# Four graph layers on one core: gate logits from TensorE products in place of a VectorE product and row sum

## The chip, the cores and the metric

The kernel runs on one core of one Trainium2 chip. The metric is the device time of one execution in microseconds (us), from three timed runs; one more execution was profiled. Two clocks of TensorE appear in the records: a granted clock of 1.00 is 2.4 GHz, one of 0.50 is 1.2 GHz, and a mean between them says which share of a stretch ran at either.

## What is computed

A graph has 12,500 nodes with 64 features and 400,000 edges, sorted by destination. Four layers follow each other; each normalises the nodes, clips below zero, gathers the source's row for every edge, weighs it, adds it up by destination, and adds the result to the nodes. The second layer projects the nodes by eight relations first, the third runs two hops and a projection, and the fourth weighs each edge by a gate. The part that matters here is the gate, which depends on nothing but the inputs:

```python
def _L3_gnn_ref(weight, ps_w, review_feat, cj, ci, src, dst):
    feat = weight * cj
    pa = jax.nn.sigmoid(review_feat @ ps_w.T)      # [400000, 64] @ [64, 1]
    msg = pa * feat[src]
    h = jax.ops.segment_sum(msg, dst, num_segments=weight.shape[0])
    return h * ci
```

All arrays are float32. The edge features are 400,000 x 64, 102 MB.

## The kernel before

The edges are worked on in 625 groups of 640 (128 partitions x K = 5). There are five hops (h = 0 to 4: one of the first layer, one of the second, two of the third, one of the fourth). Each hop handles part of the nodes as a dense matrix and the rest by gathering. The gates for hop 4 are computed early, inside hop 1, where all 625 groups are gathered and where the blocks of the dense matrix are built and stored to memory.

The engines run programs of their own, bound by semaphores. `PHASES[1]` sets the loops of hop 1: 3 passes of 5 groups with 2 blocks, then 61 passes of 10 groups with 2 blocks. Slot s % 5 (U = 5) names the buffer of a group. For group s of hop 1:

- TensorE (lines 910 to 920) runs the quads that fall to the group (`quad`, `share`: 32 quads over 10 groups, so 3 or 4 each). A quad is two products of one-hot tiles, 128 x 128 against 128 x 196, into bank 2 or 3 (line 848), with a wait for VectorE's tiles (`hot_ready`) and for ScalarE's copy of the quad before the last (`a_there`). Then `sum_group` waits for `scaled`, makes K = 5 products of `pick` against the gathered rows (line 815) and one with the carry (line 819), and raises `group_done`.
- ScalarE copies each quad out of its bank (`keep_quad`, line 663), scales the five gathered rows (`scale`, line 643), copies the group's sum out (`evacuate`, line 649), waits for the store of the group before and issues its own (line 653). After groups 0 and 5 it does `gates`: it waits for the logits, takes the sigmoid of 128 x 25 values (line 627), issues the load of the next features (line 628), and stores the gates twice.
- VectorE makes the one-hot tiles (`hot_quad`, lines 1131 and 1132, up to 8 quads ahead, `RING`), then `picks`, which waits for the sum of the group before, and, ahead of the tiles of groups 0 and 5, `products`: the 128 x 1,600 features times the weights (line 1048), then the row sum to 25 values (line 1051).
- GpSimd issues five indirect loads a group (line 551), up to five groups ahead.

The feature tile `attr` has one buffer. It holds 25 edges a partition, with the features of an edge along the partition, and it is loaded in 125 turns (IT), one per five groups. Bank 7 serves the projections between the hops (`bank[6 + s % 2]`) and nothing in a hop. Line 830 (`turn_result`) is a product of 128 x 64 or 128 x 128 weights against 64 columns, outside of hop 1; line 875 is a product of one column against one column in the setup. If a check of the inputs (`flag`) fails, all hops take a general path, `general_hop`; this run takes the fast one.

## Time and profile before

| | us |
|---|---|
| median of 3 runs | 13,407.23 (13,406.89 to 13,416.06) |
| the profiled execution, its own time | 13,403.84 |
| its span, first to last instruction | 13,401.7 |
| hop 1 in the span | 2,813 to 7,541 |
| mean granted clock of TensorE | 0.834 |

The page gives, for each engine, the busy time, its share of the span and the instructions; then 40 slices of 335 us each. The tables of waits say which engine stood idle until which other one released it; "issue" is time for which the profile shows no releaser, such as the end of a loop. In a timeline a run of like instructions is one row, with the idle time before it in brackets. PEld is the load of weights, which overlaps products.

### The profile page before, as it was taken

What the parts mean: (1) busy time and instruction counts of PE and PEld (TensorE: products, weight loads), DVE (VectorE), ACT (ScalarE), POOL (GpSimd) and SP (SyncE); (2) the same over time, 40 slices, a digit from 0 to 9 for tenths busy, and PEclk for the clock granted to TensorE, in tenths of its full rate; (3) what the DMA queues carried; (4) which work ended last, traced back from release to release, by engine and by line L of the source; (5) the groups of instructions that cost most, each with busy time, mean ns of one, the idle gap of its engine ahead of it and who ended that gap; (6) DMA issues with size and microseconds to landing.
All of it is one profiled execution on the core that took longest, in us unless ns stands there. A gap on an engine that the chain in (4) does not pass through costs nothing.

```text
span 13401.7 us, 334834 instructions
## 1 busy us (share of the span) xinstructions
PE 9790.3 (73%) x100358; PEld 8079.5 (60%) x100358; DVE 7958.9 (59%) x33887; ACT 3692.1 (28%) x10786; POOL 9056.4 (68%) x9275
## 2 busy tenths in 40 slices
PE   0888888786666666666666577776777668888887
PEld 0566666455555555555555466665676656666665
DVE  3677777566666667666666522222222267777776
ACT  0434434223333333333333200000000022222222
POOL 1677777336666666666666477776777647777776
PEclk9999999667777767777777788888888879999999
DMA  6211111244444444444444688888888811111112
GB/s 168 51 35 35 35 35 35 69 131 132 132 135 135 135 135 135 135 135 133 135 135 131 210 303 309 307 307 285 303 305 310 276 27 31 31 31 31 31 31 46
DMA packets 1141554, 1845.14 MB, mean 138 GB/s; under 512 B 514330, under 2 KB 726423, under 8 KB 1104455
## 3 DMA queue, kind: packets, MB, share of 16 engines
q1 hardware_dynamic: 427962, 1350.65, 27.7%
q0 software_dynamic: 297312, 309.50, 12.1%
q10 hardware_dynamic: 415136, 170.98, 5.3%
q8 instruction: 568, 9.31, 0.3%
q14 instruction: 576, 4.71, 0.1%
HBM read 1324.27 MB, written 542.05 MB: 139 GB/s over the span
## 4 chain that ended last, share of the span: by engine, by line
POOL 39%; PE 22%; issue 18%; ACT 6%; DMA 5%; ACTq 4%; DVE 4%; POOLq 1%; SPq 1%; DVEq 0%
POOL rows L551 39%; PE bank L848 12%; PE bank L815 5%; ACT rows L643 4%; DMA agg<-summed 3%; DMA rows<-table,idx_now 2%; PE bank L819 1%; PE bank L788 1%; PE bank L825 1%; ACT wide L663 1%; ACTq L650 1%; DVE attr L1048 1%; ACTq L653 1%; DMA wide<-agg 1%; ACTq L643 1%
## 5 line engine op out<-in xcount | busy, mean ns | idle before, releaser
L551 POOL DMA_INDIRECT rows<-table,idx_now x9175 | 8972.6, 978 | 4018.8 <-issue 3358.9
L848 PE MATMUL bank<-hot 128*128 128x196 f32 (+1 forms) x16448 | 4199.0, 395 | 395.1 <-ACT wide L663 271.2
L825 PE MATMUL bank<-wide,hs 128*64 128x64 f32 (+1 forms) x60368 | 3479.3, 262 | 385.1 <-issue 197.5
L848 PEld LDWEIGHTS bank<-hot 128*128 128x128 f32 (+1 forms) x16448 | 3098.2, 217 | 803.2 <-DVE hot L1132 300.1
L825 PEld LDWEIGHTS bank<-wide,hs 128*64 128x64 f32 x60368 | 2958.1, 147 | 872.6 <-issue 661.5
L663 ACT COPY wide<-bank 128x392 f32<-128x392 f32 x4928 | 2346.0, 486 | 3906.6 <-PE bank L848 3722.2
L815 PE MATMUL bank<-rows,pick 128*64 128x64 f32 (+1 forms) x18350 | 1609.6, 241 | 2222.6 <-DMA rows<-table,idx_now 1109.5
L815 PEld LDWEIGHTS bank<-rows,pick 128*64 128x64 f32 x18350 | 1380.1, 153 | 2671.5 <-ACT rows L643 1338.5
L1132 DVE TENSOR_SCALAR hot<-iota_row,rec 128x196 f32<-128x196 f32 x6592 | 2665.3, 404 | 0.0
L1131 DVE TENSOR_SCALAR hot<-iota_row,rec 128x128 f32<-128x128 f32 x6592 | 1868.7, 283 | 34.0 <-issue 17.9
L1110 DVE COPY idx_now<-idx_all 128x5 int32 x1835 | 330.4, 180 | 2512.1 <-DMA rows<-table,idx_now 2510.8
L1096 DVE TENSOR_SCALAR carry<-iota_col,carry_at 64x1 f32<-64x1 f32 x1835 | 369.3, 201 | 2078.6 <-PE bank L819 2072.5
L649 ACT COPY summed<-bank 64x64 f32<-64x64 f32 (+1 forms) x1835 | 378.5, 206 | 3998.9 <-PE bank L819 3848.4
L1103 DVE TENSOR_SCALAR pick<-iota_row,off,weight 128x64 f32<-128x64 f32 x4350 | 1079.1, 333 | 0.2
L1128 DVE TENSOR_SCALAR hot<-iota_h,rec 128x196 bf16<-128x196 bf16 x3264 | 933.1, 291 | 1.7 <-issue 0.2
L1127 DVE TENSOR_SCALAR hot<-iota_h,rec 128x128 bf16<-128x128 bf16 x3264 | 898.9, 280 | 57.0 <-issue 53.3
L1106 DVE TENSOR_SCALAR pick<-iota_row,off 128x64 f32<-128x64 f32 x4825 | 877.7, 273 | 1.6 <-issue 1.2
L643 ACT ACTIVATE rows<-rows,weight 128x64 f32<-128x64 f32 x3125 | 813.6, 339 | 0.3 <-DMA rows<-table,idx_now 0.3
L819 PE MATMUL bank<-summed,carry 64*64 64x64 f32 (+1 forms) x3670 | 651.5, 262 | 0.0
L819 PEld LDWEIGHTS bank<-summed,carry 64*64 64x64 f32 x3670 | 379.8, 145 | 142.6
L1048 DVE TENSOR_TENSOR attr<-attr,ps_b 128x1600 f32<-128x1600 f32 x125 | 227.6, 1821 | 166.4 <-issue 166.4
L1051 DVE TENSOR_REDUCE z<-attr 128x25 f32<-128x1600 f32 x125 | 227.7, 1821 | 4.3
(144 smaller groups left out, 1680.2 us busy)
## 6 DMA issues: line engine op xcount, KB each, us to landing
wide<-a_dram SPq DMA_DIRECT2D x896, 896.0 KB
a_dram<-wide SPq DMA_DIRECT2D x128, 1792.0 KB
a_dram<-wide SPq DMA_DIRECT2D x128, 1344.0 KB
rows<-table,idx_now POOLq DMA_INDIRECT x9175
attr<-in_edge_attr ACTq DMA_DIRECT2D x126, 800.0 KB, 5.4
table<-wide SPq DMA_DIRECT2D x49, 512.0 KB, 3.2
agg<-summed ACTq DMA_DIRECT2D x1210, 16.0 KB
table<-hs SPq DMA_DIRECT2D x4, 3136.0 KB, 8.8
```

Source lines behind the costliest of these rows:

```text
L551: pool.indirect_dma_start(out=rows[:, slot, k, 0:D], out_offset=None, in_=table[h], in_offset=bass.IndirectOffsetOnAxis(ap=idx_now[:, slot ...
L643: last = nc.scalar.mul(row, row, weight[:, bass.ds(i * (g * K) + (n * K + k), 1)])
L663: nc.scalar.copy(a_blk[n % 2][:, :, 4 * j:4 * j + 4], build[j % 2][:, 0:4 * NC].rearrange("p (n c) -> p c n", n=4)).then_inc(a_there, 1)
L815: nc.tensor.matmul(acc[s % 2][0:WIN, 0:W], pick[:, k, :], rows[:, slot, k, 0:W], start=(k == 0), stop=False)
L819: nc.tensor.matmul(acc[s % 2][0:WIN, 0:W], carry[:, slot, :], summed[:, (slot - 1) % U, 0:W], start=False, stop=True).then_inc(group_done, 1)
L825: return nc.tensor.matmul(d_acc[b][half, 0:cols], hs[:, c, :], block_c, start=(c < 2), stop=(c >= NC - 2))
L848: last = nc.tensor.matmul(build[j % 2][:, t * KEYS:(t + 1) * KEYS], hot_of[:, j % RING, t, 0:P], hot_of[:, j % RING, t, P:P + KEYS], start ...
L1103: last = nc.vector.tensor_scalar(pick[:, k, :], iota_row[:, 0:WIN], off[:, col], weight[:, col], ALU.is_equal, ALU.mult)
L1127: nc.vector.tensor_scalar(to[:, 0:P], iota_h[:, 0:P], field(1), None, ALU.is_equal)
L1128: last = nc.vector.tensor_scalar(to[:, P:P + KEYS], iota_h[:, :], field(0), None, ALU.is_equal)
L1131: nc.vector.tensor_scalar(to[:, 0:P], iota_row[:, 0:P], field(1), None, ALU.is_equal)
L1132: last = nc.vector.tensor_scalar(to[:, P:P + KEYS], iota_row[:, :], field(0), field(3 if h == 4 else 2), ALU.is_equal, ALU.mult)
```

## The change

The host lays the edge features out anew: the 25 edges that a partition holds in a turn are paired into 13 (`TURNS`), and for each pair the two times 64 features run down the 128 partitions and the 128 edges along the columns. The 26th half is zero and isn't used. The weights become a 128 x 2 block matrix `ps2`. A turn's logits are 13 products on TensorE, each with 128 x 128 features as the stationary operand (64 x 128 in the last) and the 128 x 2 weights (64 x 1 in the last) as the moving one, into 25 columns of bank 7. ScalarE takes its sigmoid from that bank. VectorE's product and row sum go. TensorE runs the 13 products at the start of groups 0 and 5, ahead of the group's quads. In the general path the memory for the sums is cleared after a wait for the table.

```diff
+TURNS = (U * K + 1) // 2
...
-        attr = sb("attr", [P, U, K * D])
-        z25 = sb("z25", [P, U * K])
+        attr = sb("attr", [2 * D, TURNS * P])
...
-        ps_b = sb("ps_b", [P, D])
+        ps2 = sb("ps2", [2 * D, 2])
...
-            sp.dma_start(ps_b[:, :], ps_w.to_broadcast([P, D])).then_inc(loaded, 16)
+            sp.dma_start(ps2[:, :], ps_w).then_inc(loaded, 16)
...
             def gates(i, per, n):
 
-                act.wait_ge(attr_used, i * per + (n + 1))
+                act.wait_ge(logits, i * per + (n + 1))
                 act.sem_inc(paced, 1)
-                nc.scalar.activation(gate25[:, :], z25[:, :], ACT.Sigmoid).then_inc(gate_ready, 1)
-                act.dma_start(attr[:, :, :], attr_d[bass.ds((i * per + (n + 1)) % IT, 1), :, :, :]
-                              .rearrange("a p u f -> (a p) u f")).then_inc(attr_in, 16)
+                nc.scalar.activation(gate25[:, :], bank[7][:, 0:U * K], ACT.Sigmoid).then_inc(gate_ready, 1)
+                act.dma_start(attr[:, :], edge_attr[bass.ds((i * per + (n + 1)) % IT, 1), :, :]
+                              .rearrange("a p f -> (a p) f")).then_inc(attr_in, 16)
...
+            def gate_logits(i, per, n):
+
+                pe.wait_ge(attr_in, i * (16 * per) + 16 * (n + 1))
+                pe.wait_ge(gate_ready, i * per + (n + 1))
+                for m in range(TURNS):
+                    rows_of = slice(0, min(2, U * K - 2 * m) * D)
+                    cols = slice(2 * m, min(2 * m + 2, U * K))
+                    last = nc.tensor.matmul(bank[7][:, cols], attr[rows_of, m * P:(m + 1) * P],
+                                            ps2[rows_of, 0:cols.stop - cols.start], start=True, stop=True)
+                last.then_inc(logits, 1)
...
@@ TensorE, general_hop @@
+                if h == 1:
+                    with pe.Fori(0, IT) as i:
+                        gate_logits(i, 1, 0)
...
@@ TensorE, fast path @@
                                 else:
+                                    if h == 1 and s % U == 0:
+                                        gate_logits(i, g // U, g0 // U + s // U)
                                     for q in share(s, g, QUADS * k):
                                         quad(h, i, k, k0 + q // QUADS, q % QUADS)
...
-            def products(i, per, n):
-                dve.wait_ge(attr_in, i * (16 * per) + 16 * (n + 1))
-                ps = ps_b[:, :].rearrange("p (o f) -> p o f", o=1).to_broadcast([P, U * K, D])
-                features = attr[:, :, :].rearrange("p u (k f) -> p (u k) f", f=D)
-                nc.vector.tensor_tensor(features, features, ps, ALU.mult).then_inc(prod_ready, 1)
-                dve.wait_ge(prod_ready, i * per + (n + 1))
-                dve.wait_ge(gate_ready, i * per + (n + 1))
-                nc.vector.tensor_reduce(z25[:, :], features, AX, ALU.add).then_inc(attr_used, 1)
...
@@ VectorE, general_hop @@
+                dve.wait_ge(table_ready, h + 1)
+                if h == 3:
+                    dve.wait_ge(rec_stored, 16 * (CH + 1 + CHG // 4))
                 nc.vector.memset(wide[:, 0:NC * (D + 1)], 0.0).then_inc(q.zeroed, 1)
-                if h == 1:
-                    with dve.Fori(0, IT) as i:
-                        products(i, 1, 0)
...
@@ VectorE, fast path @@
-                                if h == 1 and s % U == 0:
-                                    products(i, g // U, g0 // U + s // U)
...
+    def by_turn(a):
+
+        cols = np.asarray(a).reshape(IT, U, P, K, D).transpose(0, 1, 3, 4, 2).reshape(IT, U * K, D, P)
+        cols = np.concatenate([cols, np.zeros((IT, 2 * TURNS - U * K, D, P), cols.dtype)], 1)
+        return cols.reshape(IT, TURNS, 2 * D, P).transpose(0, 2, 1, 3).reshape(IT, 2 * D, TURNS * P)
...
-        "edge_attr": edge_attr_64, "edge_w": by_edge(edge_weight), "att": by_edge(edge_weight1),
+        "edge_attr": by_turn(edge_attr_64), "edge_w": by_edge(edge_weight), "att": by_edge(edge_weight1),
```

## Rows read from the trace of the kernel before

**Rows 1.** The page: span, busy time by engine, granted clock by slice

```profile
span 13401.7 us, 334834 instructions
...
PE 9790.3 (73%) x100358; PEld 8079.5 (60%) x100358; DVE 7958.9 (59%) x33887; ACT 3692.1 (28%) x10786; POOL 9056.4 (68%) x9275
...
PEclk9999999667777767777777788888888879999999
```

**Rows 2.** Busy time by stage, hop 1: us, engines, clock, DMA share, GB/s

```profile
2813.00:7541.00 4728.00, 3256.19 (x15647) 2768.94 (x15648) 3301.33 (x13417) 1877.26 (x5909) 3213.19 (x3125) 0.72 0.45 135
```

**Rows 3.** Waits in hop 1, 2,813 to 7,541 us: total, times, longest

```profile
ACT wide L663 <- PE bank L848: 1689.1, 1724, 26.0
...
PE bank L815 <- ACT rows L643: 1104.9, 623, 2.2
...
ACT gate L627 <- DMA agg<-summed: 120.4, 62, 2.4
PE bank L848 <- DVE hot L1132: 98.8, 73, 7.1
...
ACT gate L627 <- issue: 83.9, 60, 1.4
```

**Rows 4.** Timeline of TensorE over one pass of ten groups: start, us, idle before

```profile
3200.02 4.29 PE L848 MATMUL bank<-hot 128*128 128x196 f32 x12 [1.03 <-DVE hot L1132]
3206.08 1.35 PE L815 MATMUL bank<-rows,pick 128*64 128x65 f32 x10 [1.77 <-ACT rows L643]
...
3223.23 1.59 PE L848 MATMUL bank<-hot 128*128 128x196 f32 x8
...
3236.33 0.33 PE L819 MATMUL bank<-summed,carry 64*64 64x65 f32 x2
3236.59 4.08 PE L848 MATMUL bank<-hot 128*128 128x196 f32 x12
3242.43 0.80 PE L815 MATMUL bank<-rows,pick 128*64 128x65 f32 x10 [1.77 <-ACT rows L643]
```

**Rows 5.** Timeline of VectorE ahead of group 0 of the same pass

```profile
3195.31 1.82 DVE L1048 TENSOR_TENSOR attr<-attr,ps_b 128x1600 f32<-128x1600 f32 x1 [2.89 <-issue]
3197.17 1.82 DVE L1051 TENSOR_REDUCE z<-attr 128x25 f32<-128x1600 f32 x1
```

**Rows 6.** The page: the costliest group of VectorE's gate, and the features' loads

```profile
L1048 DVE TENSOR_TENSOR attr<-attr,ps_b 128x1600 f32<-128x1600 f32 x125 | 227.6, 1821 | 166.4 <-issue 166.4
...
attr<-in_edge_attr ACTq DMA_DIRECT2D x126, 800.0 KB, 5.4
```

**Rows 7.** Line 830, one turned result at either clock: ns min/median/max, then timeline

```profile
L830 PE MATMUL bank<-folded,d_t x2: 422/448/474, 8014.4 to 8014.6; 128*128 128x64 f32 x2
...
8014.35 0.69 PE L830 MATMUL bank<-folded,d_t 128*128 128x64 f32 x2
...
L830 PE MATMUL bank<-folded,d_t x2: 276/300/324, 8085.8 to 8085.9; 128*128 128x64 f32 x2
...
8085.78 0.44 PE L830 MATMUL bank<-folded,d_t 128*128 128x64 f32 x2
```

**Rows 8.** Line 875, products of one column, and their timeline

```profile
L875 PE MATMUL bank<-mins,ones x2: 163/164/164, 359.5 to 359.5; 128*1 128x1 f32 x2
...
359.48 0.19 PE L875 MATMUL bank<-mins,ones 128*1 128x1 f32 x2
```

**Rows 9.** The microsecond after TensorE's sum at 20 starts of turns

```profile
3011.40:3012.40 1.00, 1.00 (x4) 1.00 (x4) 1.00 (x6) 0.21 (x1) 0.70 (x1) 0.50 1.07 459
...
3387.10:3388.10 1.00, 1.00 (x7) 1.00 (x7) 1.00 (x6) 0.21 (x1) 0.75 (x1) 1.00 1.04 444
...
3724.70:3725.70 1.00, 0.03 (x1) 0.00 (x0) 1.00 (x6) 0.21 (x1) 0.36 (x2) 0.50 0.74 287
```

**Rows 10.** First and last of three stretches from group 0's start

```profile
3199.00:3202.00 3.00, 1.98 (x6) 1.98 (x7) 3.00 (x14) 0.48 (x2) 2.02 (x3) 0.51 0.96 382
...
3205.00:3208.00 3.00, 1.92 (x13) 1.68 (x14) 0.93 (x5) 1.16 (x6) 1.43 (x2) 0.50 0.53 143
```

More of the change, by code:

```diff
@@ L200, in gnn_kernel @@
         weighted = [False, False, True, True, True]
-        attr_d = edge_attr.rearrange("(i u p k) f -> i p u (k f)", u=U, p=P, k=K)
         nat_loaded = sem("nat_loaded")
@@ L246, in gnn_kernel @@
         attr_in = sem("attr_in")
-        prod_ready = sem("prod_ready")
         scaled = sem("scaled")
-        attr_used = sem("attr_used")
+        logits = sem("logits")
         gate_ready = sem("gate_ready")
@@ L687, in general_hop @@
                     nc.scalar.copy(merged[:, 0:width[h]], bank[1][:, 0:width[h]]).then_inc(q.merged, 1)
-            act.dma_start(attr[:, :, :], attr_d[0, :, :, :]).then_inc(attr_in, 16)
+            act.dma_start(attr[:, :], edge_attr[0, :, :]).then_inc(attr_in, 16)
             act.wait_ge(nat_stored, 32)
@@ L1247, in by_edge, with twice @@
         return np.ascontiguousarray(np.asarray(a).reshape(G, P, K).transpose(1, 0, 2).reshape(P, G * K))
+    def by_turn(a):
+        cols = np.asarray(a).reshape(IT, U, P, K, D).transpose(0, 1, 3, 4, 2).reshape(IT, U * K, D, P)
+        cols = np.concatenate([cols, np.zeros((IT, 2 * TURNS - U * K, D, P), cols.dtype)], 1)
+        return cols.reshape(IT, TURNS, 2 * D, P).transpose(0, 2, 1, 3).reshape(IT, 2 * D, TURNS * P)
+    def twice(a):
+        a = np.asarray(a).reshape(D, 1)
+        return np.block([[a, np.zeros_like(a)], [np.zeros_like(a), a]])
     arrays = {
         "x": x, "src": by_edge(src), "dst": by_edge(dst), "src_nat": src, "dst_nat": dst, "w_nat": edge_weight, "etype": by_edge(edge_type_8),
-        "edge_attr": edge_attr_64, "edge_w": by_edge(edge_weight), "att": by_edge(edge_weight1),
+        "edge_attr": by_turn(edge_attr_64), "edge_w": by_edge(edge_weight), "att": by_edge(edge_weight1),
         "cj": node_vec1, "ci": node_vec1_n2, "rel_w": L1_gnn_weight, "h_bias": L1_gnn_h_bias,
-        "loop_w": L1_gnn_loop_weight, "w_t": np.asarray(L2_gnn_W).T, "b2": L2_gnn_b, "ps_w": L3_gnn_ps_w,
+        "loop_w": L1_gnn_loop_weight, "w_t": np.asarray(L2_gnn_W).T, "b2": L2_gnn_b, "ps_w": twice(L3_gnn_ps_w),
     }
```

## The prediction, made before the changed kernel was run

> **What bounds the kernel now.** I read the page first, then the busy time by stage, then the waits and the timeline of the one stage that the change touches. [rows 1] give the span, 13,401.7 us, and TensorE as the busiest engine, with a granted clock that dips to 0.6 and 0.7 of full speed in slices 8 to 21. Slices 9 to 22 are hop 1, from 2,813 to 7,541 us: 4,728 us, in which TensorE is busy for 3,256 us, VectorE for 3,301, ScalarE for 1,877 and GpSimd for 3,213, at a mean clock of 0.72 [rows 2]. No engine is full there, so the waits decide. Every edit of the fast path lies in this stage; the two new waits of VectorE stand in the general path, which this run does not take. The other stages get nothing and lose nothing.
>
> The waits of hop 1 [rows 3] show a ring of two engines. ScalarE waits 1,689 us in 1,724 pieces for TensorE's wide products (to copy them out of the banks), and TensorE waits 1,105 us in 623 pieces, once in each of the 625 groups, for ScalarE to scale the gathered rows. The timeline of TensorE [rows 4] shows one turn of that ring: the products of one-hot tiles (4.29 us for 12 records), then 1.77 us idle until ScalarE has scaled the rows, then the 10 + 2 records of the group's sum, then at once the next group's products. Nothing in it overlaps: whatever is put on TensorE between the sum and the next products moves the whole ring, unless it fills an idle piece that is there already. VectorE is outside of the ring and ends TensorE's waiting for only 98.8 us in 73 pieces [rows 3]. This is the reading on which all else rests: the change takes work off an engine that ends few waits and puts work on the one that ends most.
>
> **Where VectorE does matter.** Hop 1 runs three loop passes of 5 groups and 61 of 10. A turn of edge features is worked on at groups 0 and 5 of a pass, so 125 turns. At group 0 VectorE has just gone through the loop's end (2.89 us idle) and then does the product and the row sum, 1.82 us each, before it makes the one-hot tiles [rows 5]; TensorE has finished its sum at 3,199.0 and starts its products at 3,200.02, after 1.03 us idle put down to VectorE. At group 5 there is no loop end, VectorE is ahead, and TensorE's products follow its sum at once (3,236.33, then 3,236.59) [rows 4]. So of the 98.8 us I put one long piece (7.1 us, at the stage's start) aside: 91.7 us over 72 pieces is 1.3 us each, and I count one piece per pass.
>
> **The change, part by part.**
>
> Removed from VectorE: 125 times 1.82 + 1.82 us, 455 us of busy time [rows 5, 6]. What hides it today is the ring of TensorE and ScalarE; its removal is worth the stall at group 0, 1.3 us a pass, and nothing at group 5. With it gone VectorE is late nowhere: it has 3.6 us more room where it had the least.
>
> Added to TensorE: 13 products per turn, at groups 0 and 5, ahead of the wide products. An f32 product shows as two records (three quads of two products are the x12 of [rows 4], one turned result is the x2 of [rows 7]), so 26 records per turn. Each loads 128 x 128 weights (the features) and moves only 2 columns. No row has that shape. From above and below: two records of a 1-column product with 1-column weights take 164 ns each and 0.19 us together, so they follow each other at some 0.03 us [rows 8], 0.7 us per turn; the wide ones with the same 128 x 128 weights and 196 columns take 4.29 us for 12, at most 0.36 us each, 9.3 us per turn. Nearest is the turned result, 128 x 128 f32 weights with 64 columns [rows 7]. There the first record lasts 474 ns and both together 0.69 us at the lower clock (1.2 GHz), so the second ends 0.216 us after the first; at the upper (2.4 GHz) it is 0.44 less 0.324, 0.116 us. Would 2 columns make that shorter? At the lower level 64 columns can't be what fills 0.216 us, since records of 65 columns with 64-column weights stand at 1.35 us for ten [rows 4], under 0.14 each. So the weight load sets the pace and stays when the columns go. I take 0.215 us and 0.11 us: 26 records are 5.6 us at the lower level and 2.9 us at the upper.
>
> The Trainium skill (TensorE: Matmul & The Clock Gate, "LDWEIGHTS (loading the stationary operand)") gives a load as columns divided by 1.2 per ns, 107 ns for 128, whatever the number of rows and the clock. An estimate by the Trainium skill would be 2.8 us in every turn, and the time some 13,650 us. The trace agrees with it at the upper level (0.116 us) and not at the lower (0.216 us); the measured pair decides.
>
> Which level holds? I opened the microsecond after TensorE's sum at 20 starts of turns, of both kinds: 17 show a granted clock of 0.50 to 0.52, three show 1.00 [rows 9] (the first of the 20, one of the three, and the last). At group 0 it then stays at 0.50 for nine microseconds, although TensorE is busy for 1.98 us of the first three and 1.92 of the last [rows 10]. I take the level at which a turn starts for its gate products.
>
> Group 0: +5.6 for the gate products, -1.3 for the stall. The wide products behind them already ran low (4.29 us for 12). Net +4.3 us.
>
> Group 5: +5.6. Its wide products take 4.08 us for 12 and can at worst become 4.29, +0.2. One thing is given back: the gate's sigmoid on ScalarE stands behind the store of that group's sum, which waits for the store before it. 62 such pieces put down to the DMA make 120.4 us, 1.94 each, and 60 without one 83.9 us, 1.40 each [rows 3]; a group that ends later finds the store landed, -0.5. Net +5.3 us.
>
> ScalarE: it reads 25 columns from a bank instead of from a tile, at the same place of its order, after the sum of group 0 or 5, long after the gate products. No row prices that difference; I take zero, and 0.1 us on 125 turns, 12 us, goes into the range. The new wait of TensorE for the feature tile asks for a load issued by ScalarE a turn before, some 37 us, and landing in 5.4 us [rows 6]: never last. It moves 832 KB in place of 800 KB, in 128 long pieces in place of 640 of 1,280 bytes; bounds are its present landing time both ways, and it is hidden. TensorE's wait for the gate is for the sigmoid of the turn before. Bank 7 is used by the projections only. The start's broadcast load becomes a small plain one: nothing.
>
> Sum: 61 x (4.3 + 5.3) = 586, and 3 x 4.3 = 13 for the short passes: 599 us. Of that, 3 turns in 20 start at the upper level and save up to 5.6 - 2.9: 125 x 0.15 x 2.7 = 51 us. Net +548. The profiled execution took 13,403.84 us (span 13,401.7), 3 us under the median of 13,407.23; 13,407 + 548 = 13,955, and I predict 13,950 us.
>
> **Rivals.**
>
> *The gate products wake the clock.* They join the sum and the wide products into a stretch of TensorE without a gap, and the clock may rise in the middle of it. For: within such stretches at group 5 the clock does rise today (the sum at 3,242.43 takes 0.80 us for ten, against 1.35 at 3,206.08 [rows 4]). Against: these products move 2 columns each, and no row shows the clock after products so narrow. The price: half of the records at either level, 13 x 0.215 + 13 x 0.11 = 4.2 us; 12 wide records at the upper level take 1.59 x 12/8 = 2.4 us [rows 4], so they give back 1.9 at group 0 and 1.7 at group 5. Group 0: 4.2 - 1.3 - 1.9 = +1.0; group 5: 4.2 - 0.5 - 1.7 = +2.0. 61 x 3.0 + 3 = 186 us: 13,590. The Trainium skill (TensorE: Matmul & The Clock Gate, Part 1, "What's actually happening") says that activity of the array releases its throttle, and the trace agrees for wide products (4.08 us of them, and then 0.80 us for the sum's ten); what products of 2 columns do no run here shows.
>
> *A load alone is as fast at the lower level.* The 0.216 us of [rows 7] might come from the 64 columns after all, and a bare load might keep the upper level's 0.11 us. Then a turn costs 2.9 us: group 0 +1.6, group 5 +2.9 + 0.2 - 0.5 = +2.6; 61 x 4.2 + 5 = 261 us: 13,670. Against: the records under 0.14 us with 65 columns. It is also what the rule of the Trainium skill on weight loads, above, would make of it.
>
> *Loads and products don't overlap.* With so few columns each record might wait for its own result: a 1-column record alone lasts 0.164 us [rows 8], on top of 0.215 us: 0.38 us, 9.9 us per turn. 61 x (8.6 + 9.6) + 3 x 8.6 = 1,136 us: 14,540. Against it: the records of [rows 8] are 164 ns long and yet 0.03 us apart.
>
> *The clock repays it all: faster.* The place is again TensorE after a turn's start. If the whole turn ran at the upper level, 2.9 us per turn is added; given back are 1.3 and 0.5, the 1.9 and 1.7 of the wide products, and the sums of groups 0, 1, 5 and 6 at 0.80 us for ten records in place of 1.35 [rows 4], with the carry's two some 0.7 each. 61 x (5.8 - 5.4 - 2.8) = -146 us: 13,260. It decides when the two turns of a pass cost under 8.2 us, that is a record under 0.16 us, and the clock is up in all four groups. For: the mean clock of 0.72 leaves room. Against: 17 of 20 turns start low.
>
> **How the numbers follow.** Forecast 0.68, clock woken 0.14, fast loads 0.06, no overlap 0.04, faster 0.05; 0.03 for a slack in the ring that hides the products. The range: the likeliest case's own, from all turns low and neither the 1.3 nor the 0.5 given back (13,407 + 599 + 61 x 1.8 + 12 = 14,128) down to a third of the records at the upper level (about 13,840), is carried down past the fast loads to the woken clock with some room: 13,560 to 14,130. Outside are the no-overlap and the faster case and tails, under 2 in 10. Under 0.2% (27 us) a measurement of this kernel can't tell a change from none. Faster 0.05, same 0.03, slower 0.92.
>
> **What would show it.** The span of hop 1 grows by some 550 us and no other stage moves. TensorE has a new group of 3,250 records with weights of 128 x 128 and 2 columns; its busy time over 125 is the price per turn, 5 to 5.6 us at a clock of 0.50. The waits of TensorE for VectorE go from 98.8 us to near zero, the 1,105 us for ScalarE's scaling stay, and VectorE's waiting for the sums grows. A mean clock in hop 1 that rises above 0.72, and wide products near 2.4 us for 12 behind the gate products, would show the first rival; a busy time of 2.9 us per turn at a clock of 0.50 the second, and records 0.38 us apart the third. I am wrong if the price of a narrow record isn't its weight load, or if the ring has slack that the timeline hides.

## The result and the profile after

The changed kernel takes 13,710.42 us, the median of 4 runs (13,698.95 to 13,750.37); the kernel before took 13,407.26 us beside it (13,406.89 to 13,416.06). The ratio is 1.0231, with a 95% interval of 1.0214 to 1.0248: slower by 303 us. The forecast was 13,950 us, slower by 548. The time lies inside the range (13,560 to 14,130) and has the forecast sign, but the loss is a little over half of the one forecast.

The profiled execution of after took 13,698.95 us. Its page, to be read beside [rows 1]:

```profile
span 13696.8 us, 340959 instructions
...
PE 10230.1 (75%) x103608; PEld 8545.9 (62%) x103608; DVE 7554.3 (55%) x33637; ACT 3694.0 (27%) x10786; POOL 8896.3 (65%) x9275
...
PEclk9998999677777777777777788888888879999998
...
L809 PE MATMUL bank<-ps,attr 128*128 128x2 f32 (+1 forms) x3250 | 560.5, 303 | 4.3 <-SPq L430 4.3
...
attr<-in_edge_attr ACTq DMA_DIRECT2D x126, 832.0 KB, 5.2
```

Its span is 295 us longer than the one in [rows 1]; the medians differ by 303. TensorE has 3,250 records more and 440 us more work, VectorE 405 us less. The gate products are L809: 560.5 us over 125 turns is 4.48 us a turn. The features' load is as quick as before (5.2 us, 5.4 in [rows 6]).

Where the time went is read first from the chain that ended last. At the end of each hop it passes through the read of the hop's sums, and these marks cut the span into stages. Before, then after (start, us):

```profile
2506.71 18.00 DMA wide<-agg
7561.57 10.67 DMA wide<-agg
...
10687.79 19.97 DMA wide<-agg
13354.86 19.89 DMA wide<-agg
```

```profile
2511.16 18.02 DMA wide<-agg
7803.89 10.59 DMA wide<-agg
...
10930.72 20.39 DMA wide<-agg
13649.83 20.03 DMA wide<-agg
```

Hop 1 with its projection goes from 5,054.9 to 5,292.7 us, +238. Hop 4, which the change does not touch, goes from 2,667.1 to 2,719.1 us, +52. The rest is +4 us at the start and some 1 us between. So there are two losses, of which only the first was forecast.

Hop 1 of after by engine (the columns of [rows 2]), its waits (as [rows 3]), and TensorE's groups of instructions by line and shape (busy us and mean ns of one, then the idle before them), first in after and then in before, from 2,813 to 7,541 us:

```profile
2813.00:7790.00 4977.00, 3594.74 (x18924) 3155.80 (x18923) 2913.50 (x13194) 1877.17 (x5918) 2996.38 (x3125) 0.76 0.44 129
```

```profile
ACT wide L661 <- PE bank L857: 2062.1, 1750, 28.9
...
PE bank L824 <- ACT rows L641: 1106.8, 624, 1.8
...
PE bank L857 <- ACT wide L661: 271.1, 247, 3.3
...
ACT gate L625 <- issue: 164.8, 122, 1.4
```

```profile
L857 PE MATMUL bank<-hot 128*128 128x196 f32 x8178 | 2332.8, 452 | 271.2 <-ACT wide L661 271.1
L824 PE MATMUL bank<-rows,pick 128*64 128x65 f32 x6240 | 565.8, 245 | 1106.8 <-ACT rows L641 1106.8
L809 PE MATMUL bank<-ps,attr 128*128 128x2 f32 x3000 | 507.7, 303 | 4.3 <-SPq L430 4.3
```

```profile
L848 PE MATMUL bank<-hot 128*128 128x196 f32 x8171 | 2480.3, 473 | 367.9 <-ACT wide L663 268.0 <-DVE hot L1132 98.8
L815 PE MATMUL bank<-rows,pick 128*64 128x65 f32 x6230 | 620.9, 260 | 1104.9 <-ACT rows L643 1104.9
```

TensorE's busy time and its waits together are the whole stage: 3,594.7 + 1,106.8 + 271.1 + 4.3 = 4,976.9 of 4,977 us. The stage is 249 us longer than in [rows 2] in these bounds, and that is 339 us more busy time less 90 us of waits: VectorE's 98.8 us [rows 3] are gone, the others grew by 9 us together. But the gate products alone are 560 us. The wide products went from 2,480.3 to 2,332.8 us, the sums from 620.9 to 565.8, and the carries are 10 us shorter: 212 us given back by work that the change does not touch. (Records of neighbouring lines overlap by some hundredths of a microsecond, so sums by line are good to a few tens of us.) The mean clock went from 0.72 to 0.76.

The two turns of the pass that [rows 4] showed, in after:

```profile
3226.25 3.15 PE L809 MATMUL bank<-ps,attr 128*128 128x2 f32 x26
3229.33 3.89 PE L857 MATMUL bank<-hot 128*128 128x196 f32 x12
3234.99 0.80 PE L824 MATMUL bank<-rows,pick 128*64 128x65 f32 x10 [1.77 <-ACT rows L641]
...
3263.59 5.79 PE L809 MATMUL bank<-ps,attr 128*128 128x2 f32 x26
3269.31 4.29 PE L857 MATMUL bank<-hot 128*128 128x196 f32 x12
3275.37 0.80 PE L824 MATMUL bank<-rows,pick 128*64 128x65 f32 x10 [1.77 <-ACT rows L641]
```

One turn's 26 records take 3.15 us (0.12 each, granted clock 1.00), the other's 5.79 us (0.22 each, granted clock 0.50). The mean of 4.48 us lies halfway. Over all 125 turns of the trace, the products of 62 ran at the lower level, those of 58 at the upper one, and in 5 the level changed. Whichever it was, the wide products behind them were slow: 59 of the 62 low turns were followed by wide products at the lower level, and the 58 high ones by wide products at a mean granted clock of 0.58, with none that stayed high.

### The profile page after: what moved, and what is told of

It is laid out like the page before. It is cut to its first block, busy times and chain, and to the rows that moved or that the text cites. A ratio compares the mean times of both kernels' runs of the same rounds, so it can differ in the third digit from the quotient of the medians.

```text
span 13696.8 us, 340959 instructions
## 1 busy us (share of the span) xinstructions
PE 10230.1 (75%) x103608; PEld 8545.9 (62%) x103608; DVE 7554.3 (55%) x33637; ACT 3694.0 (27%) x10786; POOL 8896.3 (65%) x9275
## 4 chain that ended last, share of the span: by engine, by line
POOL 38%; PE 29%; issue 16%; ACT 7%; ACTq 4%; DMA 3%; DVE 2%; POOLq 1%; SPq 1%; DVEq 0%
POOL rows L549 38%; PE bank L857 15%; ACT rows L641 5%; PE bank L824 5%; PE bank L809 4%; PE bank L828 2%; DMA rows<-table,idx_now 1%; PE bank L834 1%; PE bank L786 1%; ACT wide L661 1%; ACTq L651 1%; ACTq L641 1%; DMA wide<-agg 1%; ACTq L648 1%; ACTq L690 0%
## 5 line engine op out<-in xcount | busy, mean ns | idle before, releaser
L549 POOL DMA_INDIRECT rows<-table,idx_now x9175 | 8812.5, 960 | 4474.5 <-issue 3325.5
L857 PE MATMUL bank<-hot 128*128 128x196 f32 (+1 forms) x16448 | 4115.3, 390 | 397.2 <-ACT wide L661 273.4
L834 PE MATMUL bank<-wide,hs 128*64 128x64 f32 (+1 forms) x60368 | 3518.3, 264 | 384.9 <-issue 197.2
L834 PEld LDWEIGHTS bank<-wide,hs 128*64 128x64 f32 x60368 | 2990.2, 149 | 891.1 <-issue 679.6
L857 PEld LDWEIGHTS bank<-hot 128*128 128x128 f32 (+1 forms) x16448 | 3037.0, 213 | 762.9 <-DVE hot L1137 370.6
L824 PE MATMUL bank<-rows,pick 128*64 128x64 f32 (+1 forms) x18350 | 1562.7, 237 | 2073.8 <-ACT rows L641 1108.5
L824 PEld LDWEIGHTS bank<-rows,pick 128*64 128x64 f32 x18350 | 1333.9, 148 | 2509.6 <-ACT rows L641 1326.1
L809 PE MATMUL bank<-ps,attr 128*128 128x2 f32 (+1 forms) x3250 | 560.5, 303 | 4.3 <-SPq L430 4.3
L809 PEld LDWEIGHTS bank<-ps,attr 128*128 128x128 f32 (+1 forms) x3250 | 547.9, 261 | 17.3 <-issue 4.5
```

The costliest lines, as they stand in the source:

```text
L549: pool.indirect_dma_start(out=rows[:, slot, k, 0:D], out_offset=None, in_=table[h], in_offset=bass.IndirectOffsetOnAxis(ap=idx_now[:, slot ...
L809: last = nc.tensor.matmul(bank[7][:, cols], attr[rows_of, m * P:(m + 1) * P], ps2[rows_of, 0:cols.stop - cols.start], start=True, stop=True)
L824: nc.tensor.matmul(acc[s % 2][0:WIN, 0:W], pick[:, k, :], rows[:, slot, k, 0:W], start=(k == 0), stop=False)
L834: return nc.tensor.matmul(d_acc[b][half, 0:cols], hs[:, c, :], block_c, start=(c < 2), stop=(c >= NC - 2))
L857: last = nc.tensor.matmul(build[j % 2][:, t * KEYS:(t + 1) * KEYS], hot_of[:, j % RING, t, 0:P], hot_of[:, j % RING, t, P:P + KEYS], start ...
```

## Experiments

Twelve kernels were run, e1 to e4, e5 to e8, and e9 to e11 each on one chip, e12 alone; the kernel before ran beside each group at 13,401 to 13,410 us. All but e5 stand in the table. "Hop 1" is the distance of the chain's first two marks, "clock" the mean granted clock from 2,845 to 7,500 us, "pass" the mean time of ten groups over the last 60 passes of hop 1, from the ends of the sums in the trace.

| kernel | us, median | ratio to before, 95% | hop 1 | clock | pass |
|---|---|---|---|---|---|
| before | 13,407.3 | | 5,054.9 | 0.72 | 75.1 |
| after | 13,710.4 | 1.0231 (1.0214 to 1.0248) | 5,292.7 | 0.76 | 78.8 |
| e1 products added only | 13,806.8 | 1.0295 (1.0278 to 1.0312) | 5,453.3 | 0.73 | 81.4 |
| e2 VectorE work removed only | 13,407.0 | 1.0000 (0.9990 to 1.0010) | 5,053.6 | 0.73 | 75.1 |
| e3 after, 19 instructions more | 13,641.1 | 1.0186 (1.0165 to 1.0208) | 5,286.6 | 0.76 | 78.7 |
| e4 before, 52 instructions more | 13,405.9 | 0.9999 (0.9989 to 1.0008) | 5,053.7 | 0.73 | 75.0 |
| e6 e3, 64 columns | 13,430.3 | 1.0014 (1.0004 to 1.0023) | 5,075.6 | 0.82 | 75.1 |
| e7 e3, spread, gate at group 4 | 13,671.9 | 1.0194 (1.0177 to 1.0211) | 5,311.8 | 0.76 | 79.2 |
| e8 e7, 64 columns | 13,411.9 | 0.9999 (0.9990 to 1.0009) | 5,051.5 | 0.86 | 75.1 |
| e9 spread ahead, 64 columns | 13,397.0 | 0.9995 (0.9986 to 1.0005) | 5,053.6 | 0.79 | 75.1 |
| e10 spread ahead, 2 columns | 13,522.2 | 1.0086 (1.0070 to 1.0103) | 5,190.8 | 0.75 | 77.3 |
| e11 before, idle products added | 13,286.1 | 0.9916 (0.9899 to 0.9932) | 4,925.9 | 0.81 | 73.1 |
| e12 e9, gate work at group 2 | 13,194.0 | 0.9847 (0.9830 to 0.9863) | 4,845.7 | 0.85 | 71.7 |

**e1: the products alone.** The kernel before, with 13 narrow products that nobody reads.

```diff
+            def narrow():
+                for m in range(13):
+                    nc.tensor.matmul(bank[7][:, 2 * m:2 * m + 2], off[:, m * P:(m + 1) * P], ident[:, 0:2],
+                                     start=True, stop=True)
...
+                                    if h == 1 and s % U == 0:
+                                        narrow()
```

> The kernel before with TensorE's part of the change alone: 13 narrow products (128 x 128 weights, 2 columns) at groups 0 and 5 of each pass of hop 1, on a tile that is there, into bank 7, which nothing reads. VectorE keeps its product and row sum. Theory A (the cost is TensorE's alone; VectorE's work was hidden but for the stall of 1.3 us at group 0, which the narrow products now cover; hop 4's growth belongs to VectorE's program, which is not touched here): hop 1 grows as in the changed kernel, by some 240 us, hop 4 stays, 13,640 to 13,670 us. Rival B (VectorE's relief hides a part of TensorE's cost): without the relief it is slower than the changed kernel, 13,760 us or more.

Rival B held. Hop 1 grew by 398 us, 160 more than in after. Taking the work off VectorE is thus worth some 160 us beside the new products. Hop 1 in e1, TensorE's busy time and main waits:

```profile
2813.00:7950.00 5137.00, 3700.07 (x18924) 3264.32 (x18923) 3313.04 (x13447) 1883.16 (x5919) 3197.43 (x3125) 0.73 0.42 124
```

```profile
PE bank L820 <- ACT rows L643: 1106.8, 624, 1.8
...
PE bank L853 <- ACT wide L663: 325.9, 230, 3.3
```

No wait of TensorE for VectorE is listed here either, although VectorE keeps its work: the new products cover that stall by themselves. The 160 us are 105 us of busy time (3,700.1 against 3,594.7, at a clock of 0.73 against 0.76) and 55 us more waiting for ScalarE's copies. So VectorE's work prolongs the stage through slower products and ScalarE's copies, not through the wait that names it; how it does so was not isolated.

**e2: the removal alone.** The VectorE product and row sum are left out and the gate reads zeros.

```diff
-                act.wait_ge(attr_used, i * per + (n + 1))
+                act.wait_ge(attr_in, i * (16 * per) + 16 * (n + 1))
...
-                                if h == 1 and s % U == 0:
-                                    products(i, g // U, g0 // U + s // U)
```

> The kernel before with VectorE's part of the change alone: its product and row sum are left out in the fast path, and the gate is the sigmoid of zero, 0.5, so the last layer's weights are wrong; loads and stores of features and gates stay. Theory A: hop 1 gives back the stall, -78 us, and hop 4 grows by 52 us as in the changed kernel, since VectorE's later loops move to the same places: 13,380 us, hop 1 near 4,650 us. Rival B (the relief is worth more, in clock or in other waits): under 13,250 us.

Neither held: the time is unchanged. Hop 1 by engine in e2:

```profile
2813.00:7541.00 4728.00, 3290.73 (x15652) 2782.30 (x15652) 2908.28 (x13174) 1877.66 (x5911) 2996.97 (x3125) 0.73 0.45 135
```

VectorE's work fell by 393 us and the waits for it by 33 us (to 66.2 us), but TensorE's busy time for the same records rose by 35 us (3,256.2 in [rows 2]). What the shorter wait saved, slower products took back. Hop 4, which was to grow by 52 us, stayed too, at 2,667.1 us.

**e3: the 52 us of hop 4.** Before had 17.9 us of idle at the end of VectorE's loop in hop 4, after had 145.3 us. The diff makes VectorE's program 19 instructions shorter ahead of that loop. So e3 is after with 19 small writes put in ahead of hop 2.

```diff
+                if h == 2:
+                    for _ in range(19):
+                        nc.vector.memset(padding[:, _:_ + 1], 0.0)
```

> The changed kernel with 19 one-column fills on VectorE between hop 1 and hop 2, as many instructions as its program is shorter than before at hop 4, so that hop 4's loop stands where it stood. Theory A (VectorE's loop end in hop 4 costs 3 us a pass in place of 0.5 because of where the loop of 315 instructions lies; the Trainium skill, Runtime: NRT & Kernel Launch, Instruction fetch mechanics, says that a taken branch out of a window of two pages waits for a fetch): hop 4 back to 2,667 us, the whole 13,655 us. Rival C (hop 4 grows by its clock or by the gates' new values): no change, 13,700 us.

VectorE's waits in hop 4, before (10,690 to 13,354 us), after (10,933 to 13,649) and e3 (10,930 to 13,590):

```profile
DVE hot L1131 <- issue: 17.9, 38, 0.5
```

```profile
DVE hot L1136 <- issue: 145.3, 65, 3.3
```

```profile
DVE hot L1137 <- issue: 17.9, 38, 0.5
```

Hop 4 went back to 2,667.5 us and hop 1 stayed. Nothing but the place of the loop in VectorE's program differs, and that is worth 52 us. The Trainium skill (Runtime: NRT & Kernel Launch, "Instruction fetch mechanics") tells that a branch to instructions which are no longer held waits for a fetch. The trace agrees in so far as a loop end cost 0.5 us at most in one place and up to 3.3 us in the other; no run shows the fetch itself. It is the place that counts and not a shorter program as such: e2's is shorter too ahead of that loop (its general path keeps the gate work, so by another amount), and its hop 4 did not grow.

**e4: the same at hop 1.** The loop end of [rows 5] looked like the same thing, so before got 52 instructions ahead of hop 1.

> The kernel before with 52 one-column fills on VectorE ahead of hop 1, so that hop 1's loop of 345 instructions starts 52 further on. Theory A: if the place of a loop decides its end's cost, the 2.9 us at hop 1's loop end go and with them TensorE's stall at group 0, while hop 4 stays as it is: -78 us, 13,330 us. Rival (the loop end costs what it costs wherever it lies): within 10 us of the kernel before.

From 2,845 to 7,500 us, before, then e4:

```profile
DVE attr L1048 <- issue: 166.4, 61, 3.0
...
PE bank L848 <- DVE hot L1132: 90.1, 71, 2.5
```

```profile
PE bank L849 <- DVE hot L1133: 122.9, 73, 1.8
DVE attr L1049 <- issue: 11.0, 62, 0.2
```

The loop end is gone and the time is not; TensorE's waits for VectorE even rose. The stall at the start of a pass did go: group 0 takes 7.1 us in place of 9.0. But the other nine groups together take 1.9 us more, and a pass stays at 75.0 us. The same holds for e2, whose group 0 takes 7.2 us.

**e5: the clock by itself.** In the idle time of the start, before got 200 products of 2 columns and then 100 of 64, with 128 x 128 weights.

```diff
+            for m in range(200):
+                nc.tensor.matmul(bank[7][:, 2 * m:2 * m + 2], iota_row[:, 0:P], iota_row[:, 2:4], start=True, stop=True)
+            pe.wait_ge(group_idx, 1)
+            for m in range(100):
+                nc.tensor.matmul(bank[6][:, m:m + 64], iota_row[:, 0:P], iota_row[:, 2:66], start=True, stop=True)
```

> The kernel before with two series of products put into the quarter of a millisecond in which TensorE has nothing to do in the setup: 200 products of 128 x 128 weights and 2 columns, and, after a wait, 100 of the same weights and 64 columns. Theory A (narrow products do not raise the clock, since they leave the products behind them at the lower level in the changed kernel): the first series runs at a granted clock of 0.50 throughout, 0.21 us a record, some 86 us; the second rises to 1.00 within a few microseconds and runs at 0.11 us a record. Rival (narrow products wake the clock as well): both series run at 1.00. The whole time stays within 10 us of the kernel before.

```profile
90.23 85.50 PE L764 MATMUL bank<-iota_row 128*128 128x2 f32 x400
246.32 42.93 PE L767 MATMUL bank<-iota_row 128*128 128x64 f32 x200 [70.59 <-DVEq L1020]
```

Both series ran at the lower level's pace, 0.214 and 0.215 us a record, from the first to the last. That settles the price of a record at this pace: 2 and 64 columns cost the same, and in the first series the weight loads alone are busy for 85.44 us, so they set it. On the clock it is inconclusive. Clock records only begin later in this kernel, and 64 columns did not reach the upper pace of 0.12 us here either, though they hold it in e6. It ran once, at 13,408.06 us.

**e6: the same records with more columns.** e3, with the moving operand padded by 62 columns of zeros.

```diff
-                    last = nc.tensor.matmul(bank[7][:, cols], attr[rows_of, m * P:(m + 1) * P],
-                                            ps2[rows_of, 0:cols.stop - cols.start], start=True, stop=True)
+                    last = nc.tensor.matmul(bank[7][:, 2 * m:2 * m + 64], attr[rows_of, m * P:(m + 1) * P],
+                                            ps2[rows_of, :], start=True, stop=True)
```

> The changed kernel with the 19 instructions of the run before it, and with the 2 columns of weights filled up by zeros to 64: the same 26 records and weight loads a turn, but 64 columns stream through in each, under the load's time. Theory A (the loads set the pace, and products that stream columns hold the clock): the turn's products take no more than before at either level, the wide ones behind them run high where they now run low (4.0 to 4.2 us for 12), 2 us a turn: hop 1 shorter by 150 to 400 us, the whole 13,250 to 13,490 us. Rival (columns add time, the clock does not follow them): equal to that run or slower, 13,640 us or more.

32 times the columns, and 211 us faster than e3: theory A held. A turn of e6:

```profile
3218.12 3.25 PE L810 MATMUL bank<-ps,attr 128*128 128x64 f32 x26
3221.30 2.50 PE L858 MATMUL bank<-hot 128*128 128x196 f32 x12
3225.58 0.80 PE L825 MATMUL bank<-rows,pick 128*64 128x65 f32 x10 [1.78 <-ACT rows L642]
```

The gate products and the wide ones behind them (2.50 us in place of 3.89 and 4.29) both ran at the upper level, in the other turn of the pass too, and so in 119 of the 125 turns (61 in e3, where none of them kept it for the wide products behind). Loads, records and order are those of e3, so the columns alone decide this. The mean clock is 0.82.

**e7 and e8: out of the ring.** e3 with the 13 products in four parts, behind the wide products of groups 1 to 4, where TensorE waits for ScalarE's scaling. ScalarE's gate work moves to the end of group 4. e8 is the same with 64 columns.

```diff
-                                    if h == 1 and s % U == 0:
-                                        gate_logits(i, g // U, g0 // U + s // U)
...
+                                    if h == 1 and s % U > 0:
+                                        gate_logits(i, g // U, g0 // U + s // U, s % U - 1)
```

> The changed kernel with the 19 instructions, its 13 products of a turn split over groups 1 to 4 (3, 3, 3 and 4) and put behind the group's wide products, where TensorE waits 1.77 us for ScalarE's scaling in every group; ScalarE's gate work moves from group 0 to group 4. Theory A (cost lies only where the ring has no idle piece): 6 to 8 records take 1.3 to 1.7 us at the lower level and fit in, so hop 1 is at least as short as before, 5,055 us less at most 80: the whole 13,330 to 13,420 us. Rival (the products cost their time wherever they are): near 13,640 us.

> Both at once: the products spread over the idle pieces, with 64 columns each. Theory A: the idle pieces are now filled with products that stream columns, so the clock of hop 1 rises above the 0.72 of before and wide products and sums run high: 13,150 to 13,330 us. Rival (the clock follows something else): as the spread kernel with 2 columns.

The parts did fit into the idle time (TensorE's wait for the scaling fell from after's 1,039 to 710 us, both between 2,845 and 7,500 us), but the kernel gained nothing, because ScalarE's work at its new place cost more. Its queue in e7:

```profile
3259.32 1.12 ACTq L628 DMA_DIRECT2D attr<-in_edge_attr  x1
3260.61 1.23 ACTq L631 DMA_DIRECT2D gate_d<-gate  x1
3262.01 1.60 ACTq L632 DMA_DIRECT2D gate_nat<-gate  x1
3263.72 0.87 ACT L663 COPY wide<-bank 128x392 f32<-128x392 f32 x2 [4.36 <-issue]
```

In after the same three issues take 0.37, 0.36 and 0.39 us. In e7 they meet the stores of the big blocks at the start of a turn (339 GB/s on the DMA engines while they are issued, 54 in after), and each issue holds ScalarE for three or four times as long. In the same bursts ScalarE's issue of a group's sum took 0.48 us as ever, so the burst alone is not the whole cause. In the same stretch TensorE's wait for the copies went from 252 to 718 us. So e7 came out near its rival, and e8, at 13,412 us, between its two. Both mix two edits; e9 parts them.

**e9, e10 and e11: ScalarE back at group 0, and the clock alone.** In e9 and e10 the parts in groups 1 to 4 belong to the next turn, with 64 and with 2 columns (both with e3's 19 instructions). e11 is before with the same parts as idle products of 64 columns, that is, added work only.

```diff
+            def filler(part):
+                for m in share(part, U - 1, 13):
+                    nc.tensor.matmul(bank[7][:, 2 * m:2 * m + 64], off[:, m * P:(m + 1) * P], ident[:, 0:64],
+                                     start=True, stop=True)
...
+                                    if h == 1 and s % U > 0:
+                                        filler(s % U - 1)
```

> The 13 products of the next turn, padded to 64 columns, are spread over groups 1 to 4 behind each group's wide products, and ScalarE's gate work stays where the changed kernel has it, at the end of group 0. 19 VectorE instructions keep the loop of hop 4 in its old place. Two theories are set against each other. Theory C: a pass of ten groups is the sum of what the groups take, and the two first groups of a turn were long in e8 (13.13 and 12.67 us) only for ScalarE's late issues. Then the first groups fall to about 7.2 us, the others stay near 6.1, the pass comes to about 64 us instead of 75.1, and the kernel to 12,650 to 12,850 us. Theory D: before, e2, e4, e6 and e8 all took 75.0 to 75.1 us for a pass although their groups differ, so something else, not TensorE's work, sets 75.1 us. Then hop 1 stays near 5,052 us and the kernel at 13,390 to 13,430 us.

> As e9, but with products of two columns. Against e7 only ScalarE's gate work is back at group 0. Theory C: groups 0 and 5 lose the 5 us of late issues, the others stay at e7's 6.3 to 7.2 us, a pass takes about 69 us and the kernel 12,950 to 13,150 us. Theory D: the pass cannot go under 75.1 us, the kernel takes 13,390 to 13,430 us. A third outcome, above 13,550 us, would say that narrow products hold the clock down wherever they stand, and that ScalarE's issues were not what lengthened e7.

> The kernel before, with all of its VectorE gate work, and 13 idle products of 64 columns per turn on TensorE that nobody reads, spread over groups 1 to 4 behind the wide products. Work is only added. Theory C: the share of time at the upper clock rises from 0.43 to above 0.7, groups 1 to 4 and 6 to 9 fall to about 6.1 us, groups 0 and 5 keep about 9 and 7 us with the VectorE stall, a pass takes about 65 to 68 us, and the kernel 12,800 to 13,000 us. Theory D: the pass stays at 75.1 us and the kernel within 0.2% of 13,407 us. If the added products were only a cost, 13 of at least 0.11 us a turn for 125 turns (two records each), the kernel would take 13,450 us or more.

e11 is faster than before by 116 us, although it only adds work. Hop 1 by engine in e11:

```profile
2811.00:7412.00 4601.00, 3263.37 (x18869) 2868.00 (x18867) 3318.78 (x13412) 1858.29 (x5903) 3186.92 (x3125) 0.81 0.46 138
```

TensorE does 3,234 records more in the same busy time (3,263 against 3,256 us): its wide products fell from 2,480 to 2,134 us.

```profile
L853 PE MATMUL bank<-hot 128*128 128x196 f32 x8164 | 2134.0, 415 | 617.9 <-ACT wide L663 437.5 <-DVE hot L1139 178.2
```

Nothing in those products differs but the level at which they ran. What the stage gained shows in the waits: that for the scaling fell from 1,105 to 720 us, because the idle products fill it, and those for the copies and for VectorE grew by 170 and 79 us. The size was missed (12,800 to 13,000 expected). e11 also rules out theory D, a fixed 75.1 us: its pass takes 73.1 us. e9 looked like theory D, but its trace names two new waits in groups 1 and 6, which take 11.4 and 10.8 us:

```profile
3212.08 1.65 PE L860 MATMUL bank<-hot 128*128 128x196 f32 x4 [3.33 <-ACT wide L662]
3215.52 1.54 PE L811 MATMUL bank<-ps,attr 128*128 128x64 f32 x6 [1.79 <-DMA attr<-in_edge_attr]
```

The first part asks for features whose load was issued 5.6 us earlier, at 3,209.90 us (207.7 us of waits in hop 1), and ScalarE's gate work delays the copy. e10 fell outside all three outcomes; it is 125 us behind e9 with only the columns different.

**e12: the gate work in a quiet place.** e9, with ScalarE's gate work at the end of group 2 and the parts in groups 4, 0, 1 and 2.

```diff
-                                if h == 1 and s % U == 0:
+                                if h == 1 and s % U == U - 3:
                                     gates(i, g // U, g0 // U + s // U)
...
-                                    if h == 1 and s % U > 0:
-                                        gate_logits(i, g // U, g0 // U + s // U + 1, s % U - 1)
+                                    if h == 1 and s % U != U - 2:
+                                        gate_logits(i, g // U, g0 // U + (s + 1) // U, (s + 1) % U)
```

> As e9 (products spread and padded to 64 columns), but ScalarE's sigmoid, load and two stores stand at the end of group 2 of each turn, away from the stores of the big blocks, and the four parts of the products in groups 4, 0, 1 and 2, so that the next features have a group to land before the first part reads them. e9's groups 1 and 6 (11.38 and 10.76 us) hold a wait of 1.7 us for the load and some 2 us of late copies of ScalarE. Theory C, the pass is the sum of its groups: both go, groups 1 and 6 come down to 7 to 8 us, a pass takes 67 to 70 us and the kernel 12,900 to 13,100 us. Theory D, TensorE's clock gives back what a shorter pass takes: e2, e4 and e9 each took a stall out or put one in and stayed at 75.0 to 75.1 us; then the pass stays at 75.1 us and the kernel within 30 us of 13,402, with a lower share of the upper clock than e9's.

13,194 us: 203 under e9, and the fastest of all. Hop 1 by engine, and a group with a part in it:

```profile
2811.00:7332.00 4521.00, 3125.42 (x18901) 2735.97 (x18900) 2880.30 (x13169) 1854.40 (x5908) 2993.01 (x3125) 0.85 0.47 141
```

```profile
3204.47 1.59 PE L860 MATMUL bank<-hot 128*128 128x196 f32 x8
3206.72 0.90 PE L860 MATMUL bank<-hot 128*128 128x196 f32 x4 [0.66 <-ACT wide L662]
3207.46 1.14 PE L811 MATMUL bank<-ps,attr 128*128 128x64 f32 x8
3209.39 0.80 PE L827 MATMUL bank<-rows,pick 128*64 128x65 f32 x10 [0.80 <-ACT rows L642]
```

The wait for the load is gone, and groups 1 and 6 take 7.1 and 6.6 us. The wait for ScalarE's gate work now stands in groups 3 and 8 (8.5 and 8.8 us), which is why the size fell short of the 12,900 to 13,100 us expected. Against e11 it does the gate with 439 us less on VectorE and is 92 us faster (the kernel before took 13,402 us beside e11 and 13,401 beside e12). So the idea of the change pays off, once its products stand in idle time and keep the clock up.

## Why the prediction was right about the sign and wrong about the size

**The ring of TensorE and ScalarE: right.** The stage grew by what TensorE did more, less the wait that went; the 1,105 us for the scaling stayed at 1,107 us, as forecast.

**The price of a record: right.** 0.215 and 0.11 us were forecast from the turned result; 5.79 and 3.15 us for 26 are 0.22 and 0.12 us, and e5 gives 0.214 us. The rivals of fast loads and of no overlap are both out.

**Which level holds: the step that failed.** "I take the level at which a turn starts for its gate products", with 17 of 20 turns low, gave 5.2 us a turn, 650 us in all. Measured are 4.48 us a turn, 560 us. The sample was sound: in the last 60 passes of before, TensorE's sum is followed by a microsecond at the lower level at 99 of the 120 starts of turns. But in after only 62 of 125 turns ran low. The larger error stands beside it: everything around the new products was left at the level that it had. The wide products, sums and carries ran 212 us faster, and the forecast had nothing for that. Against 9.6 us a pass forecast for groups 0 and 5 and nothing for the rest, groups 0 and 5 grew by 6.6 us and the other eight shrank by 2.9. A level read in the trace of before belongs to that kernel's own rhythm of work and pauses, and here a change of that rhythm moved it. The rival of the woken clock had the clock give time back, and its 4.2 us a turn is near the measured 4.48, but not by its path: it had the level rise within each turn and the wide products behind follow at 2.4 us for 12. One of its two signs is there (a mean clock of 0.76) and the other is not: turns that started low stayed low (5.79 us, 4.29 us behind them), and those that were high lost the level behind (3.89 us). Wide products at the upper level behind the gate's came only with 64 columns (e6).

**What VectorE's relief is worth: wrong in kind.** It was taken as a stall given back, 1.3 us a pass, and 0.5 us for the store wait. The 98.8 us did go in after, but they go in e1 too, where VectorE is not relieved: the gate products cover them. Alone the relief is worth nothing (e2), and beside the new products 160 us (e1 against after), 105 of them as busy time of TensorE at a lower clock. It is no fixed price. The store wait did go, as forecast: 120.4 and 83.9 us before the sigmoid became 164.8 us, 40 less.

**"No other stage moves": wrong.** Hop 4 took 52 us more, since its loop moved in VectorE's program (e3). Without that the loss would have been 234 us (13,641.1 less 13,406.9), under half of the 548 forecast and nearer to the 186 of the woken clock. That the whole came out a little over half is luck: a loss in a stage for which the forecast had nothing.

**The load and the new waits: right.** 5.2 us, and no wait for it in after (the 4.3 us of L809 is one piece, at the start of the stage). It came last only in e9 and e10, where the first part stood too close behind it.

The sum in its own terms: gate products 560 in place of 650 us, VectorE's wait 99 in place of some 83, clock gains elsewhere 212 in place of 0, hop 4 52 in place of 0: 301 us together, where the profiled spans differ by 295.

**What stays open.** Why a pass takes 75.0 to 75.1 us in six kernels as different as before, e2, e4, e6, e8 and e9. It is no floor, as e11 and e12 went under it, and e9 has a cause of its own in its waits; e2 and e4 show a shorter group 0 paid back by the other groups. What makes the clock rise and fall where it does was not isolated; shown is only that columns count (e3 and e6, e7 and e8, e10 and e9).

## What to carry to other kernels

Where an engine's clock changes with its work, a new instruction's price is not only its own duration: ask what it does to the speed of the work around it, and try it once with more columns at the same number of weight loads. Put small products into idle pieces that exist, and issue transfers away from bursts and a full group ahead of their reader. And look at stages that the diff does not touch, because shortening a program can move a later loop.

## What the runs showed of the hardware that was not expected

- Products of 128 x 128 f32 weights cost 0.214 us a record with 2 columns and 0.215 with 64 (e5), and at the upper level 0.12 (after) and 0.125 (e6). In hop 1, padding them from 2 to 64 columns made the kernel 211 us (e3 to e6), 260 us (e7 to e8) and 125 us (e10 to e9) faster.
- Idle products alone made the kernel 0.84% faster (e11).
- The same loop of VectorE ended with at most 0.5 us or with up to 3.3 us of idle, by the place of its code (e3, after).
- Stalls of 2 us taken out of group 0 of a pass were paid back by the other groups (e2, e4: 75.1 and 75.0 us a pass, as before).
- The issues of ScalarE's features' load and gate stores took 0.36 to 0.39 us in a quiet stretch (after) and 1.12 to 1.60 us during the stores of the big blocks (e7), while that of a group's sum stayed at 0.48 us.
